# Attention rows of a two-layer graph attention kernel: another way for layer 2's source row, and layer 1's projection in halves

**Trace summary.** One profiled execution on the slowest core, in us unless ns is written; L12 is line 12 of the kernel. 1 busy time (PEld: TensorE's weight loads), 2 busy tenths in 40 slices (PEclk: granted clock), 3 DMA queues, 4 the chain that ended last, 5 costly groups with the idle time before them and its releaser, 6 DMA issues.

```text
span 367.6 us, 10468 instructions
## 1 busy us (share of the span) xinstructions
PE 345.5 (94%) x2801; PEld 330.9 (90%) x2801; DVE 322.0 (88%) x923; ACT 335.7 (91%) x1236; POOL 283.8 (77%) x308
## 2 busy tenths in 40 slices
PE   4759899999999999999999999999999999999975
PEld 3757798999999999999999999999999999998862
DVE  2587988899999999999999999999999998877855
ACT  3249999999999999999999999999999999999743
POOL 5537999998878889797978889797978788787520
PEclk9999999999999999999999999999999999999999
DMA  6787273436463343537353453645432323241112
GB/s 202 241 154 165 86 132 89 130 88 135 102 143 113 107 124 109 143 117 159 108 133 110 131 118 102 130 117 160 115 83 65 102 89 95 64 126 41 40 58 87
DMA packets 55113, 42.37 MB, mean 115 GB/s; under 512 B 20616, under 2 KB 46864, under 8 KB 55056
## 3 DMA queue, kind: packets, MB, share of 16 engines
q1 hardware_dynamic: 55040, 41.70, 43.2%
q10 hardware_dynamic: 16, 0.00, 0.0%
HBM read 31.07 MB, written 8.52 MB: 108 GB/s over the span
## 4 chain that ended last, share of the span: by engine, by line
PE 80%; ACT 7%; issue 4%; DVE 3%; POOL 3%; DMA 2%; SPq 1%; ACTq 0%; DVEq 0%; POOLq 0%
PE p_xl L502 15%; PE p_xl L523 14%; PE p_o L488 14%; PE p_o L542 7%; PE p_xl L531 7%; PE p_xl L549 7%; PE p_turn L464 7%; PE p_hT L512 3%; ACT e L348 2%; PE p_o L475 2%; DMA b_all<-in_L_gnn_b_dram 2%; ACT z L374 2%; POOL zpre L299 1%; PE p_o L452 1%; PE p_o L453 1%
## 5 line engine op out<-in xcount | busy, mean ns | idle before, releaser
L281 POOL TENSOR_TENSOR h1T_lo<-h1T,h1T_hi 128x512 fp32r<-128x512 f32 x64 | 86.3, 1349 | 39.9 <-DVE h1T L694 28.5
L348 ACT ACTIVATE e<-z,minus_top 128x128 f32<-128x128 f32 x256 | 102.5, 446 | 0.0
L299 POOL TENSOR_TENSOR zpre<-arow,maskT 128x512 f32<-128x512 f32 x64 | 91.5, 1430 | 5.4 <-DMA arow<-a_scr 5.4
L374 ACT ACTIVATE z<-zpre,xl 128x128 f32<-128x128 f32 x256 | 84.4, 441 | 0.1
L290 POOL TENSOR_TENSOR prob<-e,rden 128x512 f32<-128x512 f32 x64 | 66.6, 1040 | 11.1 <-DVE rden L602 9.9
L523 PE MATMUL p_xl<-w_hi,h1T_hi 128*128 128x258 f32 x256 | 69.6, 304 | 0.4 <-DVE xl L596 0.4
L488 PE MATMUL p_o<-probT,xl 128*128 128x128 f32 x512 | 68.8, 277 | 0.4
L523 PE MATMUL p_xl<-w_lo,h1T_hi 128*128 128x258 f32 x256 | 64.2, 282 | 0.0
L502 PE MATMUL p_xl<-w_hi,hT_hi 128*128 128x260 f32 x256 | 57.2, 305 | 7.0 <-DVE xl L587 6.1
L488 PEld LDWEIGHTS p_o<-probT,xl 128*128 128x128 f32 x512 | 62.2, 192 | 1.6 <-issue 1.4
L348 ACT ACTIVATION_READ_ACCUMULATOR e<-z,minus_top 128x1 f32 x256 | 62.6, 246 | 0.0
(11 more groups left out here) (82 smaller groups left out, 797.2 us busy)
## 6 DMA issues: line engine op xcount, KB each, us to landing
arow<-a_scr SPq DMA_DIRECT2D x64, 256.0 KB, 3.6
out_dram<-result SPq DMA_DIRECT2D x64, 128.0 KB, 3.4
xs<-in_x_dram SPq DMA_DIRECT2D x15, 512.0 KB, 5.3
adj_raw<-in_adj_dram SPq DMA_DIRECT2D x16, 256.0 KB, 4.1
a_scr<-xl SPq DMA_DIRECT2D x64, 2.0 KB, 2.0
arow<-in_L_gnn_W_dram SPq DMA_DIRECT2D x2, 256.0 KB, 3.2
w<-in_L_gnn_W_dram SPq DMA_DIRECT2D x1, 512.0 KB, 7.3
xs<-in_x_dram SPq DMA_DIRECT2D x1, 384.0 KB, 6.2
```

The source lines that it names most:

```text
L281: pool.tensor_tensor(h1T_lo[:, q], h1T[:, q], h1T_hi[:, q].bitcast(fp32), ALU.subtract)\
L299: pool.tensor_tensor(slots(zpre[:, q]), arow[:, b % 4].rearrange("p (s a) -> p a s", a=4), maskT[:, g % MS, c].unsqueeze(1).to_broadcast([ ...
L348: last = act.activation(e[:, q, its], z[:, q, its], ACT.Exp, bias=minus_top[:, q, a:a + 1], accum_out=den[:, q, a:a + 1])
L374: last = act.activation(z[:, q, its], zpre[:, q, its], ACT.Prelu, bias=xl[:, b % XS, 1, FEAT + a:FEAT + a + 1], alpha=SLOPE)
```

**Starting point.**

| what | value |
|---|---|
| median of 3 runs | 370.67 us |
| profiled execution | 369.47 us, span 367.6 us |
| TensorE busy | 345.5 us (94% of the span) |
| ScalarE busy | 335.7 us (91%) |
| VectorE busy | 322.0 us (88%) |
| GpSimd busy | 283.8 us (77%) |
| chain that ended last | PE 80%, ACT 7%, issue 4%, DVE 3%, POOL 3%, DMA 2% |
| granted TensorE clock, mean | 0.999 |

**Task.**

```python
def gat_layer(x, mask, W, a_src, a_dst, bias, concat):
    xl = (x @ W).reshape(B, N, H, F)
    asrc = jnp.einsum('bnhf,hf->bnh', xl, a_src)
    adst = jnp.einsum('bnhf,hf->bnh', xl, a_dst)
    e = jax.nn.leaky_relu(asrc[:, :, None, :] + adst[:, None, :, :], NEG_SLOPE)
    e = jnp.where(mask[..., None], e, NEG_INF)
    attn = jax.nn.softmax(e, axis=1)
    out = jnp.einsum('bsdh,bshf->bdhf', attn, xl)
    if concat:
        out = out.reshape(B, N, H * F)
    else:
        out = out.mean(axis=2)
    return out + bias

mask = (adj > 0) | jnp.eye(N, dtype=bool)[None]
h = jnp.maximum(_layernorm(x, axis=-1), 0.0)
h = jax.nn.elu(gat_layer(h, mask, W1, att_src1, att_dst1, b1, concat=True))   # 4 heads of 128
x = x + gat_layer(h, mask, W2, att_src2, att_dst2, b2, concat=False)          # 1 head of 256
```

**Modification.** Layer 2's source column of each graph is written to DRAM and read back broadcast to all partitions, and GpSimd adds the mask to it in SBUF; the splitting, the transpose, ScalarE's copy of the rows and the two bf16 matmuls per graph are gone. Graphs 62 and 63 get their layer 2 row from TensorE, as a diagonal matrix times a matrix of ones, and so does graph 0 in layer 1. Layer 1's projection is computed half by half, each half with its own semaphore and its own eviction. Layer 1's results are carried scaled by e (through the inverse standard deviation, b1 and a scale of 1/e on W2), so that the exponential of the elu needs a scale and no bias tile. All distances between stages and the order of the instructions inside an iteration are new, and the loop runs from t = -32 to 63 in place of -50 to 65. The diff is cut to its core.

```diff
-        FIRST, LAST = -50, 65
+        FIRST, LAST = -32, 63
...
+                b = t + 9
+                if graph(b) and b < NB - 2:
+                    g, c = b // G, b % G
+                    wait(sp, "xl2_ready", b + 1)
+                    sp.dma_start(a2_scr[b], xl2[:, g % 3, c, DO:DO + 1]).then_inc(S[f"col2_out{b % 4}"], 16)
...
+                b = t + 9
+                if graph(b) and b < NB - 2:
+                    wait(sp, f"col2_out{b % 4}", 16 * (b // 4 + 1))
+                    wait(sp, "zpre2_ready", b - 3)
+                    sp.dma_start(arow2[:, b % 4], a2_scr[b].rearrange("s a -> (s a)").partition_broadcast(128))\
+                      .then_inc(S[f"row2_in{b % 4}"], 16)
...
+                b = t + 17
+                if graph(b) and b > 0:
+                    wait(sp, f"acol_out{b % 4}", 16 * ((b + 3) // 4))
+                    wait(sp, "zpre_ready", b - 4)
+                    sp.dma_start(arow[:, b % 4], a_scr[b].rearrange("s a -> (s a)").partition_broadcast(128))\
+                      .then_inc(S[f"arow_in{b % 4}"], 16)
...
+                pool.tensor_scalar(var_eps[:, :], mean_var[:, g % 3, :, 1], EPS, 1.0 / E ** 2, ALU.add, ALU.mult)\
...
-            def split(src, res, part, done, step, last):
-                pool.tensor_copy(part[0], src).then_inc(S[step], 1)
-                wait(pool, step, done + 1)
-                pool.tensor_tensor(res, src, part[0], ALU.subtract).then_inc(S[step], 1)
-                wait(pool, step, done + 2)
-                pool.tensor_copy(part[1], res).then_inc(S[step], 1)
-                wait(pool, step, done + 3)
-                pool.tensor_tensor(part[2], res, part[1], ALU.subtract).then_inc(S[last], 1)
...
+                b = t + 5
+                if graph(b) and b < NB - 2:
+                    g, c = b // G, b % G
+                    q = b % 2
+                    wait(pool, f"row2_in{b % 4}", 16 * (b // 4 + 1))
+                    wait(pool, f"maskT_in{g % 2}", 16 * (g // 2 + 1))
+                    wait(pool, "z2_ready", b - 1)
+                    pool.tensor_tensor(zpre2[:, q], arow2[:, b % 4], maskT[:, g % MS, c], ALU.add).then_inc(S["zpre2_ready"], 1)
...
-                if t % G == 0 and group((t + 4) // G):
-                    g = (t + 4) // G
-                    wait(pool, "xl2_ready", G * (g + 1))
-                    wait(pool, "rows2_done", g - 1)
-                    split(xl2[:, g % 3, :, DO], cols2_res[:, :], [cols2_part[:, g % 2, NP * p:NP * p + 4] for p in range(3)],
-                          3 * g, "cols2_step", "cols2_ready")
...
+                if graph(b):
+                    g, c = b // G, b % G
+                    q = b % 2
+                    wait(act, "zpre2_ready", min(b + 1, NB - 2))
+                    wait(act, "e2_ready", b - 1)
+                    wait(act, "top2_ready", b - 1)
+                    if b >= NB - 2:
+                        act.wait_ge(S["score2_done"], b - NB + 3)
+                    act.activation(z2[:, q], zpre2[:, q] if b < NB - 2 else p_o2[:, q, 0:128], ACT.Prelu,
+                                   bias=xl2[:, g % 3, c, DO + 1:DO + 2], alpha=SLOPE).then_inc(S["z2_ready"], 1)
...
+                    act.activation(w2[:, :, 0:DO], w2[:, :, 0:DO], ACT.Copy, scale=1.0 / E).then_inc(S["w2_scaled"], 1)
...
-                    wait(act, "score2_done", G * (g - 1))
-                    wait(act, "e2T_ready", G * g - 1)
-                    if g == 0:
-                        wait(act, "rows2_done", 1)
-                    act.activation(rows2[:, g % 2], p_rows2, ACT.Copy).then_inc(S["rows2_ready"], 1)
...
+                    act.activation(elu_exp[:, q], p_o1[:, :], ACT.Exp, scale=1.0 / E).then_inc(S["eexp_ready"], 1)
...
-                    nc.tensor.matmul(p_o2[:, q, 0:128], ident_bf[:, :], maskT[:, g % MS, c, :], start=True, stop=False)
-                    nc.tensor.matmul(p_o2[:, q, 0:128], pick[:, c, :], rows2[:, g % 2], start=False, stop=True)\
-                      .then_inc(S["score2_done"], 1)
...
-                if t % G == 3 and group((t + 5) // G):
-                    g = (t + 5) // G
-                    wait(pe, "cols2_ready", g + 1)
-                    nc.tensor.transpose(p_rows2, cols2_part[:, g % 2], ident_bf[:, :]).then_inc(S["rows2_done"], 1)
...
+                if t == 61:
+                    wait(pe, "diag2_ready", 1)
+                    wait(pe, "result_ready", NB - 3)
+                    nc.tensor.matmul(p_o2[:, 0, 0:128], ident_bf[:, :], maskT[:, (NG - 1) % MS, G - 2, :], start=True, stop=False)
+                    nc.tensor.matmul(p_o2[:, 0, 0:128], unit[:, :], hn[:, 0, 0:128], start=False, stop=True)\
+                      .then_inc(S["score2_done"], 1)
...
+                b = t + 13
+                if graph(b):
+                    q = b % 2
+                    if b == 0:
+                        pe.wait_ge(S["w1_lo_ready"], 2)
+                    wait(pe, "hT_hi_ready", b + 1)
+                    wait(pe, "hT_lo_ready", b + 1)
+                    wait(pe, "xl0_ready", b)
+                    for c in range(KC):
+                        for n, w in enumerate((w1_hi, w1_lo)):
+                            nc.tensor.matmul(p_xl[:, 0, 0:XW], hT_hi[:, q, c, :], w[:, c, 0, :],
+                                             start=(c == 0 and n == 0), stop=False)
+                    for c in range(KC):
+                        mm = nc.tensor.matmul(p_xl[:, 0, 0:XW], hT_lo[:, q, c, :], w1_hi[:, c, 0, :],
+                                              start=False, stop=(c == KC - 1))
...
+                if t == -11:
+                    pe.wait_ge(S["diag0_ready"], 1)
+                    pe.wait_ge(S["unit_ready"], 1)
+                    nc.tensor.matmul(p_turn[:, :], unit[:, :], zpre[:, 1], start=True, stop=True).then_inc(S["row0_done"], 1)
...
+                if t == -10:
+                    dve.wait_ge(S["xl0_ready"], 1)
+                    dve.tensor_tensor(slots(zpre[:, 1]), ident[:, :].unsqueeze(1).to_broadcast([128, H, 128]),
+                                      xl[:, 0, 0, FEAT:XW].unsqueeze(2).to_broadcast([128, H, 128]), ALU.mult).then_inc(S["diag0_ready"], 1)
...
+                if graph(b):
+                    g, c = b // G, b % G
+                    if b == 0:
+                        dve.wait_ge(S["b1_ready"], 1)
+                    wait(dve, "xl0_done", b + 1)
+                    wait(dve, "rstd_ready", g + 1)
+                    wait(dve, "o1_done", b - XS + 1)
+                    dve.scalar_tensor_tensor(out=xl[:, b % XS, 0], in0=p_xl[:, 0, 0:XW], scalar=rstd[:, g % 3, c:c + 1], in1=b1_all[:, 0],
+                                             op0=ALU.mult, op1=ALU.add).then_inc(S["xl0_ready"], 1)
...
+                if t == 58:
+                    wait(dve, "xl2_ready", NB - 1)
+                    dve.tensor_scalar(hn[:, 0, 0:128], ident[:, :], xl2[:, (NG - 1) % 3, G - 2, DO:DO + 1], None, ALU.mult)\
+                       .then_inc(S["diag2_ready"], 1)
...
+                    dve.scalar_tensor_tensor(out=h1T[:, q], in0=elu_exp[:, q], scalar=E, in1=p_o1[:, :],
+                                             op0=ALU.min, op1=ALU.max).then_inc(S["h1T_ready"], 1)
...
+                if t == -10:
+                    dve.wait_ge(S["row0_done"], 1)
+                    dve.wait_ge(S["maskT_in0"], 16)
+                    dve.tensor_tensor(slots(zpre[:, 0]), slots(p_turn[:, :]),
+                                      maskT[:, 0, 0].unsqueeze(1).to_broadcast([128, 4, 128]), ALU.add).then_inc(S["sum0_ready"], 1)
```

More of the change, by code:

```diff
@@ L159, in body @@
             def body(t):
[L160 to L166, removed]
+                b = t + 9
[3 more added lines that the diff above has]
+                    sp.dma_start(a2_scr[b], xl2[:, g % 3, c, DO:DO + 1]).then_inc(S[f"col2_out{b % 4}"], 16)
+                if t % G == 0 and group((t + 16) // G):
+                    g = (t + 16) // G
+                    wait(sp, "mask_ready", g + 1)
+                    wait(sp, "zpre2_ready", G * (g - MS + 1))
+                    wait(sp, "zpre_ready", G * (g - MS + 1) - 1)
+                    sp.dma_start(maskT[:, g % MS], neg_mask[:, g % 2].rearrange("p c n -> p (c n)"), transpose=True)\
+                      .then_inc(S[f"maskT_in{g % 2}"], 16)
+                b = t + 17
+                if graph(b) and b > 0:
+                    wait(sp, "xl0_ready", b + 1)
+                    sp.dma_start(a_scr[b], xl[:, b % XS, 0, FEAT:XW]).then_inc(S[f"acol_out{b % 4}"], 16)
+                if t % G == 3 and group((t + 25) // G):
+                    g = (t + 25) // G
+                    if g >= 2:
+                        load_x(g)
+                b = t + 2
                 if graph(b):
@@ L169, in body @@
                     sp.dma_start(out[b], result[:, b % 4]).then_inc(S[f"stored{b % 4}"], 16)
[L170 to L182, removed]
+                if t % G == 3 and group((t + 21) // G):
+                    g = (t + 21) // G
```

(165 more changed lines are left out.)

336 lines of the change are left out of this document (107 added, 229 removed).

**Effect.** Run time went up by 102.8%.

The changed kernel takes 753.89 us (median of 4 runs, 749.11 to 757.83) against 371.45 us, a ratio of 2.028 (95% interval 2.017 to 2.038). The forecast was 358.5 us.

A forecast was written before the change was run, and what follows sets the result against it. The prediction took ScalarE to set the pace at about 5.05 us per graph. Gains of 4 us there, 4 at the start and 3 to 4 at the end, about 12 us, lead from 370.7 to 358.5 us, range 350 to 367.

The forecast's parts named there:

- The two extra transfers per graph and GpSimd's extra sum [...] fit beside it: Steady part: the added transfers and the sum, about a quarter of 1430 ns, fit beside ScalarE's pace of about 5.05 us.
- GpSimd's sum: Steady part, per graph: GpSimd's extra sum costs about a quarter of 1430 ns and fits beside ScalarE's pace.
- TensorE down to 4.99 us per graph: Steady part: losing two bf16 matmuls, 0.12 us per graph, TensorE could go from about 5.11 to about 4.99 us.
- ScalarE, expected to hold the pace at 5.05 us: Steady part: ScalarE, as full as TensorE, loses only the copy of the rows and sets about 5.05 us per graph.
- the 4 us forecast: Steady part: 4 us gained in all, with ScalarE setting the pace at about 5.05 us per graph.
- Start and end: Filling: graph 0's row by TensorE replaces most of a 5.4 us wait, 4 us gained; draining: rows per graph, 3 to 4 us.
- The other side, "374 us": Steady part: VectorE's 0.23 us spare and waits stretch graphs to 5.25 us; 62 lose 8 us, start gains 4; slower: 0.08.

**Why the prediction was wrong.**

**The main cause.** The changed kernel is paced by the round trip of layer 2's source column through DRAM. SyncE's queue issues the write of a graph's column and, in the same iteration, waits for it to land before it issues the row's read; and the write, 128 elements of 4 bytes side by side in 512 bytes of DRAM, lands 9.9 us after its issue, where the column before took 2.0 us. The queue waits 510.8 us for it in 62 waits, and the 62 row reads follow each other at 11.2 us, where a graph took 5.11 us. Each half of this, the slow write and the wait in the same iteration, is shown by taking it away. With 16-byte elements in the same order the kernel takes 503.6 us, with the read one iteration later but 4-byte elements 514.5 us, with both 406.0 us, against 753.9 us as changed. What makes such a write costly is that its elements are packed: added to the kernel before, where nothing waits for it, it makes 498.7 us of 371 us, and with the same 4-byte elements 16 bytes apart the kernel takes 373.1 us. (The spacing alone was not tried in the changed kernel.)

**The step that failed: "The two extra transfers per graph and GpSimd's extra sum [...] fit beside it".** The forecast held that the added transfers cost nothing beside TensorE and ScalarE; it gave no landing time and no wait for them. In bytes they do fit: the changed kernel moves 46.20 MB against 42.37. What they cost is the time to landing and the place in the queue. The diff shows the place: the write of graph t + 9 and the wait for it stand in one iteration, while the kernel before read the row of graph t + 14 in the iteration that wrote the column of graph t + 16, two iterations between the two. Even the 3.3 to 3.7 us that layer 1's column took at the start of the changed kernel would have been more than half of a 5.11 us iteration. The length of 9.9 us could not be read from the trace before, which has no such write; the wait could be read from the diff.

**GpSimd's sum.** Priced at a quarter of 1430 ns, 360 ns; it took 432 ns. That was right enough and without effect.

**TensorE down to 4.99 us per graph.** This term was right, and hidden. In the kernel with 16-byte elements and the read one iteration later, the same matmuls follow each other at 4.99 us in undisturbed stretches (203.53, 208.52, 213.51 us). ScalarE, expected to hold the pace at 5.05 us, did not hold it there. Over 62 graphs that would be 0.12 x 62 = 7 us, an estimate, against the 4 us forecast, had the rows come in time.

**Start and end.** Four us were forecast from graph 0's row by TensorE. The first weight load of layer 1's product with the probabilities starts at 33.6 us in the changed kernel and at 35.7 us before: 2 us. For the end 3 to 4 us were forecast. From the last of these products to the end of the span it is 17.6 us with both faults mended, that is with 16-byte elements and the read one iteration later (384.16 to 401.8 us), and 19.2 us before (348.37 to 367.6 us): 1.6 us. By these measures both terms were about twice too large and had the right sign; both are small beside the loss.

**The other side, "374 us".** The rival named was VectorE, with the eviction cut in two and tighter waits that stretch a graph to 5.25 us. It was not this: VectorE is busy 322.0 us in both kernels, a graph passes in 4.99 us where the rows come in time, and what VectorE waits for in the changed kernel is, for 370.5 us, the stores of the result, which land after 9.7 us in place of 3.4.

**What stays open.** With both faults mended the kernel still takes 406.0 us and not 360. GpSimd waits 60.8 us there for layer 2's row, in 27 waits; 45.9 us of them are one wait in each of eleven groups of four graphs, for the row read that is issued right behind the group's loads of 512 and 256 KB. No run moved these loads. How much comes from the change's order and how much from that experiment's own wider rows (58.51 MB moved against 46.20) was not separated, and nothing here shows that the change can be made faster than the kernel before. What packed elements meet in DRAM stays open too.

**What to carry to other kernels.**

For every row that goes through DRAM, count three things: the time to landing of the write, where the wait for it stands in the issuing queue, and where the read stands in relation to its use. Put at least one iteration between write and read in the same queue, and do not let the read stand behind a wait for later graphs: with 16-byte elements, one iteration later took 406.0 us here, none 503.6 us, and two, with the read behind such a wait, 523.0 us. Look at the layout of a small write at its destination too, not only at its bytes: here 512 packed bytes landed after 9.9 us, and the 256 KB row reads of the same kernel after 4.8 us.

**What the runs showed of the hardware.**

- A write of 128 elements of 4 bytes side by side in DRAM landed after 9.9 us in the changed kernel (9.2 and 9.4 us with the rows read one and two iterations later). Added to the kernel before with 16 bytes between their starts, 128 such elements landed after 3.8 us, and 128 elements of 16 bytes after 3.6 us. In one case nothing was moved for the last 5 us before the landing.
- The slow write also delays others: stores of 128 KB issued behind it landed after 9.7 us in place of 3.4, and in the kernel before with the extra write reads of 256 KB after 9.1 us in place of 3.6.
- The packed writes take time on the DMA engines: with the same packets and bytes the queue's packets took 67.4% of the 16 engines' 500.2 us, and 49.2% of 372.3 us with the elements 16 bytes apart.
- TensorE's granted clock went down to the 1.2 GHz level in the waits and was still there when work began again (0.50 from 722 to 723 us; mean 0.80 in the changed kernel, 0.976 with both faults mended). So fewer matmuls, 2665 against 2801, took 453.3 us of busy time in place of 345.5.
